# Two of five weighted slot copies per round on GpSimd, and the expert choice written in natural order

### What is the reference?

```python
x = x + gnn(layernorm(x), ...)                      # first stages
logits = layernorm(x) @ Wr + br                     # [3125, 8]
top_p, top_idx = top_k(softmax(logits), 2)          # two experts a node
weights = top_p / top_p.sum(-1, keepdims=True)
h = gelu((xn * ln_g[e] + ln_b[e]) @ W1[e] + b1[e])  # per expert e
y = h @ W2[e] + b2[e]
x = x + weights[0] * y[top_idx[0]] + weights[1] * y[top_idx[1]]
```

### Which lines change?

Of the five weighted copies of each round, GpSimd makes those of the first two tiles, ScalarE those of the last three; TensorE waits for both. `chosen` is laid out by tile and then by expert, so that VectorE writes it in the order in which it reads; the two counting matmuls read it by expert and then by tile, with a step of eight elements.

```diff
-            chosen = arr("chosen", [NX, NT], F16)
+            chosen = arr("chosen", [NT, NX], F16)
...
+            pool_hots = sem("pool_hots")
...
+                    pool.wait_ge(iotas_ready, 10)
+                    for u in range(2 * NG):
+                        pool.wait_ge(tile_hots, u + 1)
+                        wait_from_first(pool, hots_used, u - 1)
+                        for t in range(2):
+                            no = u // 2 * TG + t
+                            ins = pool.tensor_scalar(slot_hot[:, u % 2, t, 1, :], slot_hot[:, u % 2, t, 0, :],
+                                                     tok_c[:, no:no + 1], None, ALU.mult)
+                        ins.then_inc(pool_hots, 1)
...
                     for u in range(2 * NG):
                         act.wait_ge(tile_hots, u + 1)
                         wait_from_first(act, hots_used, u - 1)
-                        for t in range(TG):
+                        for t in range(2, TG):
...
-                    flat = chosen[:].rearrange("p e t -> p (e t)")
-                    pe.matmul(p_tot[:, 0:NT * NX], ones_h[:], flat, start=True, stop=True)
-                    pe.matmul(p_later[:, 0:NT * NX], later_h[:], flat, start=True, stop=True).then_inc(ranks_ready, 1)
+                    by_expert = chosen[:].rearrange("p t e -> p e t")
+                    pe.matmul(p_tot[:, 0:NT * NX], ones_h[:], by_expert, start=True, stop=True)
+                    pe.matmul(p_later[:, 0:NT * NX], later_h[:], by_expert, start=True, stop=True).then_inc(ranks_ready, 1)
...
                         pe.wait_ge(token_hots, u + 1)
+                        pe.wait_ge(pool_hots, u + 1)
                         pe.wait_ge(row_hots, u + 1)
...
-                        return V.tensor_tensor(chosen[:, :, at].rearrange("p e t -> p t e"), both[:, at, :], per_tile(valid[:, at]),
+                        return V.tensor_tensor(chosen[:, at, :], both[:, at, :], per_tile(valid[:, at]),
                                                ALU.mult)
```

### What did one profiled run look like?

The page is one execution under the profiler, slowest core; times in us unless marked ns, Lnnn a source line. Parts: engine busy times, 40 slices in busy tenths (PEclk is TensorE's granted clock), DMA queues, the critical chain, the costliest instruction groups (busy, mean ns, idle before and its releaser), DMA issues. The chain is left out here.

```text
span 1052.3 us, 21295 instructions
## 1 busy us (share of the span) xinstructions
PE 837.3 (80%) x5571; PEld 564.9 (54%) x5571; DVE 693.5 (66%) x1825; ACT 396.1 (38%) x988; POOL 534.5 (51%) x560
## 2 busy tenths in 40 slices
PE   5999987767667766767666666935999999999997
PEld 2544444544334433444443334924777777777775
DVE  4886836766666666676676566885666666666664
ACT  4444431112212222121220000654666666666664
POOL 2200007777777777777777776001444444444442
PEclk9999998986776678676787878556999999999999
DMA  7754454454555545455444333840233233232332
GB/s 234 270 193 181 180 195 135 144 144 144 155 146 145 154 146 152 146 151 148 146 145 130 106 104 87 262 131 27 43 53 50 47 53 48 48 53 46 51 51 29
DMA packets 71835, 128.15 MB, mean 122 GB/s; under 512 B 14262, under 2 KB 46798, under 8 KB 71598
## 3 DMA queue, kind: packets, MB, share of 16 engines
q0 software_dynamic: 29520, 66.19, 26.1%
q1 hardware_dynamic: 27534, 42.96, 11.7%
q10 hardware_dynamic: 14672, 17.63, 5.5%
HBM read 86.80 MB, written 39.94 MB: 120 GB/s over the span
## 5 line engine op out<-in xcount | busy, mean ns | idle before, releaser
L786 POOL DMA_INDIRECT gathered<-y_table,pair_table x391 | 373.7, 956 | 245.4 <-POOLq L231 126.5
L841 PE MATMUL p_sum<-gathered,hot_w 128*128 x830 | 317.1, 530 | 159.7 <-SPq L777 153.7
L841 PEld LDWEIGHTS p_sum<-gathered,hot_w 128*128 128x128 f32 x830 | 193.7, 258 | 278.4 <-issue 251.1
L865 DVE TENSOR_TENSOR acc<-p_sum,acc 128x256 f32 x415 | 175.9, 424 | 167.1 <-PE p_sum L841 160.2
L1352 PE MATMUL p_h<-xe_h,w1h 128*128 128x128 f16 x896 | 176.7, 221 | 2.2 <-DVE xe_l L1409 2.2
L1352 PE MATMUL p_h<-xe_h,w1l 128*128 128x128 f16 x896 | 176.4, 220 | 0.0
L1352 PE MATMUL p_h<-xe_l,w1h 128*128 128x128 f16 x896 | 176.4, 221 | 0.0
L1362 PE MATMUL p_y<-w,h_h 128*128 x448 | 170.4, 381 | 1.5 <-DVE h_l L1431 1.4
L1281 POOL DMA_INDIRECT out<-y,slot_add x56 | 88.6, 1582 | 160.9 <-PE p_x L1329 135.6
L1305 ACT ACTIVATE h<-p_h,params 128x128 f32<-128x128 f32 x448 | 128.3, 368 | 108.5 <-PE p_h L1352 107.4
L851 DVE TENSOR_SCALAR hot_w<-iota_row,pair_table 128x128 f32<-128x128 f32 x415 | 152.2, 368 | 2.8 <-PEq L231 2.8
(11 more groups left out here) (239 smaller groups left out, 893.2 us busy)
## 6 DMA issues: line engine op xcount, KB each, us to landing
y_table<-ystage SPq DMA_DIRECT2D x48, 512.0 KB, 2.6
x_first<-in_L_ffn_W ACTq DMA_DIRECT2D x64, 256.0 KB, 3.0
gathered<-y_table,pair_table POOLq DMA_INDIRECT x391, 2.8
out<-acc SPq DMA_DIRECT2D x5, 640.0 KB
xn_table<-xn SPq DMA_DIRECT2D x5, 640.0 KB, 3.9
wg<-in_L_gnn_W SPq DMA_DIRECT2D x8, 256.0 KB, 6.3
x_in<-in_x SPq DMA_DIRECT2D x3, 640.0 KB, 5.4
w1h<-in_x SPq DMA_DIRECT2D x1, 1280.0 KB
```

Source lines behind the costliest of these rows:

```text
L786: pool.indirect_dma_start(out=gathered[:, (t + 1) % RING, :], out_offset=None, in_=y_table[:, :], in_offset=bass.IndirectOffsetOnAxis(ap=r ...
L841: pe.matmul(p_sum[p % SUMS][:, 0:D], hot_w[:, p % HOTS, :], gathered[:, ds(need[p % UNROLL] % RING, 1), :].rearrange("p a d -> p (a d)"), ...
L865: V.tensor_tensor(here, p_sum[p % SUMS][:, 0:D], here, ALU.add).then_inc(added, 1)
```

### What were the times without the change?

| what | value |
|---|---|
| profiled execution, its own time | 1053.61 us |
| span of its records | 1052.3 us |
| graph layer until the first residual | to 656.5 us |
| rounds, first `slot_hot` to last matmul | 700.27 to 715.53 us |
| first gather of the expert stage | 717.59 us |
| ScalarE weighted copy, 128x56 f16, 50 of them | 326 ns each, start to start about 250 ns |
| other VectorE operations on 200 f32 elements in the choice | 0.36 or 0.37 us |
| GpSimd scalings of 128x25 f32 (three) | 302, 314 and 347 ns |
| the two counting matmuls behind `chosen` | from 695.15 us, 0.33 and 0.37 us |

### Faster or slower?

About level: a run takes 0.32% more time than it did.

The changed kernel takes 1056.67 us (median of 8 runs, 1055.94 to 1057.31); the kernel before, run beside it, takes 1053.34 us. The ratio is 1.0032 with a 95% interval of 1.0023 to 1.0042: slower by 3.3 us, small but clear of the noise.

The account below looks back on a forecast made before the run. ScalarE was taken to pace the rounds; with the change, GpSimd and VectorE taking turns. Eight steps cost 2.8 to 4.8 us more, `chosen` gives back 0.68: about 3.0 us slower, 1056.8 us, range 1052.4 to 1059.4.

Parts of the forecast that it names:

- What bounds the rounds before: Rounds before the first gather: ScalarE's 45 weighted copies without a gap set 1.25 us a round; VectorE needs only 1.09 us.
- That GpSimd and VectorE would block each other: Rounds: GpSimd's copies and VectorE's operations with two SBUF inputs block each other, as a select took 1.20 us, elsewhere 0.29.
- Who waits: Rounds: engines take turns, VectorE's 1.27 us plus 0.16 to 0.29 us per copy: 1.6 to 1.85 us a round, not 1.25.
- The gain from the order of `chosen`: Write of `chosen`: shrinks from 1.05 to some 0.37 us, 0.68 us gained; matmuls reading with a step may return a little.
- The tail: Behind the last `row_hot`: two copies and 0.65 us of matmuls, about as long as before the change.
- The other side: Rounds: GpSimd's copies slip between VectorE's operations, VectorE paces at 1.09 us, kernel takes 1051.3 us; faster by over 0.2%: 0.11.

### Why was the prediction right, and where its steps were off?

The prediction was 1056.8 us, 3.0 us slower; measured were 1056.67 us, 3.3 us slower. That GpSimd and VectorE would hold each other up at a cost of some 0.4 us a round was right; that the time came out within 0.2 us is luck in part, as the account of who waits failed and the gain from the order of `chosen` was put at twice its size.

**The main cause.** Each round's two GpSimd copies read SBUF while VectorE runs operations with two inputs in SBUF, and have to wait. In the changed kernel they take up to 1208 ns; with the constant rows that VectorE compares with (`iota_slot`, `iota_row`) moved to PSUM, and nothing else of the rounds changed, all twenty take 421 to 431 ns, a round takes 1.09 us in place of 1.68 us, and the kernel takes 1051.94 us in place of 1056.67. Before the change, with ScalarE setting the pace, a round took 1.25 us; eight steps at 0.435 us more are the 3.48 us that the traces show. With the two GpSimd copies alone, `chosen` written in its old order, the kernel took 1056.93 us, 3.5 us more than before.

**What bounds the rounds before.** The prediction read 45 ScalarE copies without a gap, 1.25 us a round, against 1.09 us that VectorE needs. That held: with the contention taken away by the rows in PSUM, the kernel with the work shared out ran at 1.09 us a round.

**That GpSimd and VectorE would block each other.** The step was read from one pair of rows of the kernel before: a select on GpSimd that took 1.20 us beside a two-input VectorE operation and 0.29 us elsewhere. It held. Just before that select, beside the same VectorE operation (656.55 to 658.04 us), GpSimd had filled a 128x128 f16 tile, which reads nothing, and did not wait: it took 0.20 us, like the fills of 128x128 f32 and int32 elsewhere. The row is from the kernel before:

```profile
656.84 0.20 POOL L993 MEMSET ones_h<- 128x128 f16 x1
```

The Trainium skill, "SBUF — State Buffer", section "Who interferes with whom", says that a VectorE instruction with two SBUF inputs contends with a GpSimd instruction that reads SBUF and not with one that only writes it; these rows agree, and so does the kernel with the counting rows in PSUM, whose copies took 421 to 431 ns instead of up to 1208.

**Who waits.** This step failed, though its number came out. The prediction let the engines take turns: VectorE's two operations out of overlap, 1.27 us, and held up by 0.16 to 0.29 us for each copy, 1.6 to 1.85 us a round. In the trace VectorE is hardly held up: its operations keep their overlap, and the second `row_hot` of a pair grows from 0.82 to 0.85 us. GpSimd waits. VectorE fills both buffers of the one-hot tiles in a burst of 2.32 us; in it only the first copy gets through; the second ends 0.29 us after the burst. TensorE then needs 0.09 us to start and 0.63 us for its matmuls, and VectorE starts again 0.04 us later. The sum is 3.37 us for two rounds, 1.68 us each, within the predicted band by another way. That the size was met is luck. A kernel with one copy a round on GpSimd and four on ScalarE told the two pictures apart: taking turns would have made it 1.43 to 1.56 us a round, while in this picture the loop closes after the first copy, at 1.25 us. It took 1.26 us a round, and 1052.54 us in all against 1053.42 us before, no difference that can be told.

**The gain from the order of `chosen`.** The term was 0.68 us and should have been about 0.31 us. The write shrank as said, from 1.05 to 0.37 us, but the prediction had put the counting matmuls' reading with a step at "a little": it took 0.37 us. With the new order alone, write to scan took 1.42 us instead of 1.73; its time of 1052.54 us against 1053.42 us can't be told from no difference.

**The tail and the rest.** The tail behind the last round was to be as long as before; it is 0.13 us longer. The profiled run of the changed kernel also gained 0.34 us between the first residual and the write of `chosen`, 37.09 us instead of 37.43, and lost 0.29 us in the expert stage. The change touches nothing in either. In the other four kernels the first of these stretches took 37.34 to 37.45 us, whether the second residual, which waits for a load of x, came 5.15 or 5.71 us after the first; so that load does not account for the 0.34 us, and its cause stays open. Sum in the trace: 3.48 + 0.13 - 0.31 = 3.30 us, and these two differences of runs.

**The other side.** If GpSimd's copies slipped between VectorE's operations and cost it nothing, the time was to be 1051.3 us. In the changed kernel they cost VectorE next to nothing, and the time came out 5.4 us higher all the same, for they did not slip in: the price belongs to a kernel in which neither engine waits. With the contention taken away the kernel took 1051.94 us, 1.5 us less than before instead of the 2.5 us of that case. Of the 1.0 us that is missing, the order of `chosen` explains 0.37 us; the rest lies within the scatter of the times.

### What carries over to other kernels?

In these traces GpSimd ran freely beside VectorE only where GpSimd's operation read no SBUF or VectorE's took at most one input from it. So look at which of VectorE's inputs is constant, and put that one in PSUM, where it cost VectorE nothing here. Don't ask only whether the relieved engine was the bottleneck (it was), but which engine the new one will have to wait for. In a loop through two buffers, the time of a blocked helper doesn't count by its sum: with one blocked copy a round the rounds were as long as with none on GpSimd (1.26 against 1.25 us), and the second cost 0.42 us a round, since only what TensorE waits for last closes the loop.

### What did the runs show of the hardware?

A waiting GpSimd operation was not served at each of VectorE's boundaries. In the changed kernel VectorE's operations overlap when they follow each other without a wait (a `slot_hot` starts at 706.66 us, the `row_hot` before it ends at 706.75); the GpSimd copy that started at 706.11 ended at 707.32, behind the following `slot_hot`, and not between 706.75 and 707.03. At the end of a burst the waiting copy ended 0.29 us later, where a copy alone takes 0.42 us: by these numbers part of its work was done while it waited.

A copy of 128x56 f16 on GpSimd, each row times its node number, takes 0.42 us alone and 0.39 us from start to start; ScalarE takes 0.33 us and 0.25 us. Three on ScalarE and two on GpSimd then both take 0.81 us.

Reading f16 with a step of 16 bytes made TensorE's two matmuls of 200 columns start 0.33 us apart instead of 0.12, at a granted clock of 0.5 (1.2 GHz) in both kernels. Writing f16 with a step of 50 bytes had made VectorE take 1.05 us for 200 elements instead of 0.37 us. The Trainium skill, "SBUF — State Buffer", section "Door 1: The DMA port swizzle", notes lines of 16 bytes in SBUF and a penalty for each access that goes to a new one. Both rows agree with that; no run here varied the step further.
